# One-hots compared chunk by chunk in SBUF, 11 of 13 picks split, gathers released by VectorE, layer 1 with its weights loaded

## The edit

The one-hots of slots 1 to 12 are no longer made by one comparison of 2048 (2560) elements that reads the ids from PSUM and a table of row numbers: ScalarE copies the ids of a slot from PSUM to SBUF, less the first row of each partition, and VectorE compares that copy with the constants 0 to 7 (9), one instruction of 256 elements a chunk. Slot 0 keeps the old form. Slots 3 and 6 are split too. Gather k from 4 on waits for VectorE step k - 4, in place of the memsets between the gathers. The table loads are cut finer. Layer 1 loads its weights and streams `x`, so that its output is already turned: the transposes of `h1` and their copies go, and layer 2 comes in parts between the layer 1 products. The pair products (0, 1) now stand ahead of the last fill. ScalarE moves 6 in place of 7 blocks of tile 1, with the first part of its ReLU between them.

```diff
 NOH = 13
-SPLIT = (2, 4, 5, 7, 8, 9, 10, 11, 12)
+SPLIT = (2, 3, 4, 5, 6, 7, 8, 9, 10, 11, 12)
 NCH, NCH_BIG = 8, 10
...
 TURN_AFTER = ((3, 5, 7, 8), (9, 11, 13, 13))
-MOVES_BY_ACT = 7
+MOVES_BY_ACT = (7, 6)
 MOVES_BEFORE_PAIRS = 2
+MOVES_BEFORE_RELU = 4
 SPREAD_LATE = 1
...
 DENSE_WEIGHTS = (20, 21, 22)
-PACED = 26
+GATHERS_AHEAD = 4
 SEL_BY_POOL = 4
...
 PICK_AGAIN = 8
-TABLE_LOADS = ((0, 1), (1, 2), (2, 3), (3, 4), (4, 6), (6, 9), (9, 13))
+TABLE_LOADS = ((0, 1), (1, 2), (2, 3), (3, 4), (4, 6), (6, 8), (8, 10), (10, 12), (12, 13))
+ID_BUFS = 11
 LOADS_FIRST = 3
...
+    DVE_ORDER = [("onehot", i) for i in range(OH_BUFS)]
+    for i in SPLIT:
+        DVE_ORDER.append(("lo", i))
+        if OH_BUFS <= i + 2 < NOH:
+            DVE_ORDER.append(("onehot", i + 2))
...
         ident = sb("ident", [P, P])
-        row_of = sb("row_of", [P, NCH_BIG], I32)
+        row_of = sb("row_of", [P, NCH + 1], I32)
         idx = sb("idx", [P, U, F], I32)
...
         ids_r = sb("ids_r", [NOH, B], F32R)
+        ids_from_first = sb("ids_from_first", [P, ID_BUFS, B])
+        minus_first = sb("minus_first", [P, 2])
         sel = sb("sel", [NOH, NOH, P], F32R)
...
             "p (u k n) -> p u k n", u=U, k=NS)
-        h1_flat = tbl_raw[:, 0:2 * N1, :].rearrange("p (u k) d -> p u (k d)", u=U)
-        h1 = tbl_raw[:, 2 * N1:4 * N1, :].rearrange("p (u k) d -> p u k d", u=U)
+        h1 = tbl_raw[:, 0:2 * N1, :].rearrange("p (u k) d -> p u (k d)", u=U)
         h2 = sb("h2", [P, U, H2])
         y = sb("y", [P, U])
-        pause = h2[:].rearrange("p u n -> p (u n)")
         y_row = sb("y_row", [U, P])
...
         l1_out = [l1_bank, turn_bank[LATE_FILLS % TB]]
-        h1_turn = [gram_bank[0:HALVES], gram_bank[HALVES:]]
         l2_out = [fill_bank(len(FILLS) - U + u)[:, 0:H2] for u in range(U)]
...
         spread_bank = gram_bank + [l1_bank]
-        SPREADS = 2 * len(spread_bank)
+        SPREADS = 2 * len(spread_bank) - 1
+        def spread_pair(i):
+            return (i + 1) // 2
         def ids_everywhere(i):
-            return spread_bank[i // 2 % len(spread_bank)][:, i % 2 * B:(i % 2 + 1) * B]
+            if i == 0:
+                return spread_bank[0][:, 0:B]
+            at = (i - 1) % 2 * B
+            return spread_bank[1 + (spread_pair(i) - 1) % (len(spread_bank) - 1)][:, at:at + B]
         idx_landed = sem("idx_landed")
-        paused = sem("paused")
         ids_rows_landed = sem("ids_rows_landed")
...
         def _(pool):
             nc.gpsimd.iota(row_of[:, 0:NCH], pattern=[[1, NCH]], base=0, channel_multiplier=NCH).then_inc(row_of_made, 1)
-            more = NCH_BIG - NCH
-            nc.gpsimd.iota(row_of[:, NCH:], pattern=[[1, more]], base=P * NCH, channel_multiplier=more).then_inc(row_of_made, 1)
+            nc.gpsimd.iota(row_of[:, NCH:], pattern=[[1, 1]], base=0, channel_multiplier=NCH_BIG).then_inc(row_of_made, 1)
             nc.gpsimd.memset(ones[:], 1.0).then_inc(ones_made, 1)
...
                     nc.gpsimd.memset(x[:, u], 1.0).then_inc(x_set, 1)
-                elif 0 < k < PACED:
-                    n = pauses_before(k)
-                    if n:
-                        pool.wait_ge(paused, n)
-                    nc.gpsimd.memset(pause, 0.0).then_inc(paused, 1)
+                if k >= GATHERS_AHEAD:
+                    step, i = DVE_ORDER[k - GATHERS_AHEAD]
+                    if step == "onehot":
+                        pool.wait_ge(onehot_made, i + 1)
+                    else:
+                        pool.wait_ge(lo_made, SPLIT.index(i) + 1)
...
             def layer1_dense(u):
                 pe.wait_ge(w_dense_made, len(DENSE_WEIGHTS))
-                nc.tensor.matmul(l1_out[u][:], dense[:, u * P:(u + 1) * P], w_dense_sb[:, 0, :], start=True, stop=False)
+                nc.tensor.matmul(l1_out[u][:], sel[0:1, 1, :], sel[0:1, 0:N1, :].rearrange("p k n -> p (k n)"),
+                                 start=True, stop=False)
+                for k in range(N1):
+                    nc.tensor.matmul(l1_out[u][:, k * P:(k + 1) * P], w_dense_sb[:, 0, k * P:(k + 1) * P],
+                                     dense[:, u * P:(u + 1) * P], start=False, stop=False)
             def layer1_pairs(u):
                 pe.wait_ge(rest_landed, 16)
-                pe.wait_ge(moved_by_act, (u + 1) * MOVES_BY_ACT)
-                pe.wait_ge(moved_by_dve, (u + 1) * (len(MOVES) - MOVES_BY_ACT))
-                for c in range(CHUNKS):
-                    mm = nc.tensor.matmul(l1_out[u][:], x[:, u, c, :], w_pairs_sb[:, c, :],
-                                          start=False, stop=c == CHUNKS - 1)
+                pe.wait_ge(moved_by_act, sum(MOVES_BY_ACT[0:u + 1]))
+                pe.wait_ge(moved_by_dve, (u + 1) * len(MOVES) - sum(MOVES_BY_ACT[0:u + 1]))
+                for k in range(N1):
+                    at = slice(k * P, (k + 1) * P)
+                    for c in range(CHUNKS):
+                        mm = nc.tensor.matmul(l1_out[u][:, at], w_pairs_sb[:, c, at], x[:, u, c, :],
+                                              start=False, stop=k == N1 - 1 and c == CHUNKS - 1)
                 mm.then_inc(l1_made, 1)
-            def turn_h1(u):
-                for part in range(HALVES):
-                    pe.wait_ge(h1_flat_made, HALVES * u + part + 1)
-                    for k in range(part * N1 // 2, (part + 1) * N1 // 2):
-                        col = k * P - part * H1 // 2
-                        mm = nc.tensor.transpose(h1_turn[u][part][:, col:col + P], h1_flat[:, u, k * P:(k + 1) * P], ident[:])
-                    mm.then_inc(h1_turned, 1)
...
-            def layer2(u):
-                for k in range(N1):
-                    if k % (N1 // 2) == 0:
-                        pe.wait_ge(h1_made, HALVES * u + k // (N1 // 2) + 1)
-                    mm = nc.tensor.matmul(l2_out[u], h1[:, u, k, :], w2_sb[:, k, :], start=False, stop=k == N1 - 1)
-                mm.then_inc(l2_made, 1)
+            def layer2(u, part):
+                pe.wait_ge(h1_made, HALVES * u + part + 1)
+                for k in range(part * N1 // 2, (part + 1) * N1 // 2):
+                    mm = nc.tensor.matmul(l2_out[u], h1[:, u, k * P:(k + 1) * P], w2_sb[:, k, :], start=False, stop=k == N1 - 1)
+                if part == HALVES - 1:
+                    mm.then_inc(l2_made, 1)
             def spread(i):
...
                                       start=True, stop=True)
-                if i % 2 or i == NOH - 1:
+                if i % 2 == 0:
                     mm.then_inc(ids_spread, 1)
...
                 if FILLS[n] == ("pick", SPREAD_LATE):
-                    pe.wait_ge(onehot_made, -(-(NOH - SPREADS) // 2) * 2)
+                    pe.wait_ge(ids_copied, NOH - SPREADS)
                     for i in range(SPREADS, NOH):
...
+            pair_products(0, 1)
             fill(last)
-            pair_products(0, 1)
+            pe.wait_ge(bank_copied, len(FILLS) - 1)
+            layer2_bias(0)
             pe.wait_ge(bank_copied, len(FILLS))
             pair_products(1, 0)
-            layer2_bias(0)
             layer2_bias(1)
...
             layer1_pairs(0)
+            layer2(0, 0)
             layer1_pairs(1)
-            turn_h1(0)
-            turn_h1(1)
-            layer2(0)
-            layer2(1)
+            layer2(0, 1)
+            layer2(1, 0)
+            layer2(1, 1)
             pe.wait_ge(y_made, U)
...
+            def copy_ids(i):
+                act.wait_ge(ids_spread, spread_pair(i) + 1)
+                act.wait_ge(minus_first_made, 1)
+                if i > ID_BUFS:
+                    act.wait_ge(onehot_made, i - ID_BUFS + 1)
+                first = minus_first[:, 1:2] if i == BIG else minus_first[:, 0:1]
+                nc.scalar.activation(ids_from_first[:, i % ID_BUFS, :], ids_everywhere(i), ACT.Identity,
+                                     bias=first).then_inc(ids_copied, 1)
...
-            def relu1(u):
+            def relu1(u, part):
                 act.wait_ge(l1_made, u + 1)
-                for part in range(HALVES):
-                    at = slice(part * H1 // 2, (part + 1) * H1 // 2)
-                    nc.scalar.activation(h1_flat[:, u, at], l1_out[u][:, at], ACT.Relu).then_inc(h1_flat_made, 1)
+                at = slice(part * H1 // 2, (part + 1) * H1 // 2)
+                nc.scalar.activation(h1[:, u, at], l1_out[u][:, at], ACT.Relu).then_inc(h1_made, 1)
+            for i in range(1, SPREADS):
+                copy_ids(i)
             act.wait_ge(dense_landed, 16)
...
                 copy_fill(n)
+                if FILLS[n] == ("pick", SPREAD_LATE):
+                    for i in range(SPREADS, NOH):
+                        copy_ids(i)
             act.wait_ge(x_set, U)
...
             copy_fill(middle)
+            copy_pairs(0, 1)
             copy_fill(last)
-            copy_pairs(0, 1)
             move_some(0, 0, MOVES_BEFORE_PAIRS)
             copy_pairs(1, 0)
-            move_some(0, MOVES_BEFORE_PAIRS, MOVES_BY_ACT)
```

(64 more changed lines are left out.)

## The computation

```python
B, F, D = 2048, 26, 128                      # 12 tables of 1000 rows, 4 of 1250, 9 of 12500, 1 of 125000
e = jnp.stack([tbl_t[ids[:, t]] for t in range(26)], axis=1)      # (B, 26, 128)
sd = jnp.einsum('bfd,bd->bf', e, dense)
ss = jnp.einsum('bfd,bgd->bfg', e, e)
z = concat([dense, sd, ss[:, iu, ju]])       # the 325 pairs above the diagonal
h = concat([z, dense])                       # 607 columns
h = maximum(h @ W_top1 + b_top1, 0)          # 512
h = maximum(h @ W_top2 + b_top2, 0)          # 256
y = h @ W_top3                               # 1
```

## The kernel as it stood

| | |
|---|---|
| time, median of 3 (lowest to highest) | 76.14 us (75.67 to 76.20) |
| time of the profiled execution | 75.64 us |
| its span (slowest core; all cores 72.3 to 73.9) | 73.9 us |
| busy: PE / PEld / DVE / ACT / POOL | 64.8 / 54.0 / 51.2 / 31.7 / 43.2 us |
| HBM read | 10.93 MB |

### Profiler output for the unedited kernel

How to read it: one execution, slowest core, us unless ns; L and a number is a source line. 1 busy time by engine, 2 the same in 40 slices (tenths; PEclk the granted TensorE clock), 3 DMA queues, 4 the chain that set the end, 5 groups by cost and what they waited for, 6 DMA issues and landing times.

```text
span 73.9 us, 1590 instructions; the slowest of 8 cores (72.3 to 73.9 us)
## 1 busy us (share of the span) xinstructions
PE 64.8 (88%) x665; PEld 54.0 (73%) x665; DVE 51.2 (69%) x61; ACT 31.7 (43%) x55; POOL 43.2 (58%) x60
## 2 busy tenths in 40 slices
PE   2699999999999999999999399995699868599960
PEld 2589878887988999898989396683698632347820
DVE  0189999599899999999999994003219898207221
ACT  2910001900692985059998314305223949703000
POOL 5399999999899999889998999960000000000000
DMA  0959999998999999999830111111000000000000
GB/s 1 79 126 308 278 284 313 324 335 295 337 313 370 315 328 330 276 343 322 318 128 4 36 36 36 36 44 36 0 4 9 4 9 0 0 0 0 0 0 1
DMA packets 2454, 11.04 MB, mean 149 GB/s; under 512 B 735, under 2 KB 878, under 8 KB 1934
## 3 DMA queue, kind: packets, MB, share of 16 engines
q1 hardware_dynamic: 1588, 9.21, 40.2%
q0 software_dynamic: 832, 1.71, 9.0%
q10 hardware_dynamic: 26, 0.01, 0.1%
HBM read 10.93 MB, written 0.00 MB: 148 GB/s over the span
## 4 chain that ended last, share of the span: by engine, by line
POOL 54%; PE 14%; DMA 8%; DVE 8%; issue 7%; ACT 4%; POOLq 1%
POOL rows L345 35%; POOL h L337 15%; DMA rows<-in_tbl_dram,idx 5%; PE turn_bank L440 5%; DVE tbl_raw L600 4%; PE turn_bank L419 4%; POOL first_sb L328 3%; ACT x L547 3%; DMA idx<-in_ids_dram 3%; DVE x L626 3%; PE gram L391 3%; PE gram L429 2%; POOLq L159 1%; POOL x L332 1%; ACT tbl_raw L535 1%
## 5 line engine op out<-in xcount | busy, mean ns | idle before, releaser
L345 POOL DMA_INDIRECT rows<-in_tbl_dram,idx x26 | 27.6, 1060 | 5.2 <-issue 4.1
L586 DVE TENSOR_TENSOR onehot<-gram,row_of 128x2048 fp32r<-128x2048 f32 (+1 forms) x11 | 25.2, 2330 | 1.0 <-PE gram L444 1.0
L371 PE MATMUL turn_bank<-onehot,tbl_raw 128*128 128x256 f32 x68 | 17.1, 413 | 0.0
L371 PEld LDWEIGHTS turn_bank<-onehot,tbl_raw 128*128 128x128 f32 x68 | 14.1, 211 | 2.2
L378 PE MATMUL turn_bank<-onehot,tbl_hi 128*128 128x256 f32 x56 | 14.2, 293 | 1.2 <-DVE tbl_lo L594 1.2
L380 PE MATMUL turn_bank<-onehot,tbl_lo 128*128 128x256 f32 x56 | 13.6, 282 | 0.0
L507 ACT CAST tbl_hi<-tbl_raw 128x1024 fp32r<-128x1024 f32 x9 | 9.6, 1069 | 7.8 <-DMA tbl_raw<-in_packed_dram 7.8
L594 DVE TENSOR_TENSOR tbl_lo<-tbl_raw,tbl_hi 128x1024 fp32r<-128x1024 f32 x9 | 11.2, 1239 | 1.2 <-ACT tbl_hi L507 1.1
L378 PEld LDWEIGHTS turn_bank<-onehot,tbl_hi 128*128 128x128 f32 x56 | 10.6, 190 | 1.7 <-ACT slots L530 1.6
L337 POOL MEMSET h<- 128x512 f32 x20 | 10.8, 541 | 0.0
L380 PEld LDWEIGHTS turn_bank<-onehot,tbl_lo 128*128 128x128 f32 x56 | 10.7, 191 | 0.0
(11 more groups left out here) (57 smaller groups left out, 71.2 us busy)
## 6 DMA issues: line engine op xcount, KB each, us to landing
tbl_raw<-in_packed_dram SPq DMA_DIRECT2D x1, 2048.0 KB, 26.5
tbl_raw<-in_packed_dram SPq DMA_DIRECT2D x3, 512.0 KB, 9.9
tbl_raw<-in_packed_dram SPq DMA_DIRECT2D x1, 1536.0 KB, 19.6
rest_sb<-in_w_rest_dram SPq DMA_DIRECT2D x1, 1280.0 KB, 32.2
tbl_raw<-in_packed_dram SPq DMA_DIRECT2D x1, 1024.0 KB, 14.7
first_sb<-in_w_first_dram SPq DMA_DIRECT2D x1, 776.0 KB, 28.6
tbl_raw<-in_packed_dram SPq DMA_DIRECT2D x1, 640.0 KB, 8.2
rows<-in_tbl_dram,idx POOLq DMA_INDIRECT x26, 7.2
```

The source lines that it names most:

```text
L345: nc.gpsimd.indirect_dma_start(rows[u][:, n, :], None, tables[t], bass.IndirectOffsetOnAxis(ap=idx[:, u, t:t + 1], axis=0),).then_inc(rows ...
L371: mm = nc.tensor.matmul(bank[:, 0:B], table(i)[:, c, :], onehot[i % OH_BUFS][:, c, :].bitcast(F32), start=c == 0, stop=c == chunks - 1)
L586: nc.vector.tensor_tensor(onehot[i % OH_BUFS][:, 0:chunks], ids_everywhere(i).unsqueeze(1).to_broadcast([P, chunks, B]), row_of[:, 0:chunk ...
```

## Expected

Two queues feeding each other up to 52 us were taken to bound the kernel: GpSimd's gathers, with VectorE pacing the picks. Gathers and tail gave 76.1 - 3.8 - 1.7 = 70.6 us; for contention 70.9, range 68.8 to 74.6.

## On the chip

Run time went up by 1.5%.

| | before | after |
|---|---|---|
| time, median of 20 runs (lowest to highest) | 75.95 us (75.39 to 76.76) | 79.37 us (76.39 to 95.53) |
| time of the profiled execution | 75.64 us | 81.82 us |
| its span (slowest core; all cores) | 73.9 us (72.3 to 73.9) | 80.1 us (72.6 to 80.1) |
| busy PE / DVE / ACT / POOL | 64.8 / 51.2 / 31.7 / 43.2 us | 66.4 / 46.5 / 38.2 / 42.0 us |

The ratio of the times is 1.0146, 95% interval 1.0099 to 1.0192: slower by 1.5%. It compares only the executions in which no core was far behind its neighbours (five after, at 76.39 to 77.49 us); the other executions after were later still.

What follows compares the result with a forecast made beforehand.

Steps and rivals of the forecast that it cites:

- Cost of a one-hot: VectorE's eight-chunk one-hot: between at least 0.5 us and 2.64 at the old rate, middle 1.6 taken, against 2.20 before.
- VectorE 34 us in place of 41, so the picks end some 4 us earlier: VectorE's pick work: 2.2 + 12 x 1.6 + 11 x 1.14 = 34 us; with TensorE's saving, picks end some 4 us earlier.
- Splitting two more picks saves TensorE 3.2 us: TensorE's picks 3 and 6: split, they take 1.9 us each in place of 3.5 in f32, saving 2 x 1.6 us.
- Gathers 3.8 us earlier: GpSimd's gathers: three memsets gone (1.6 us), run-up about 2 us earlier, last lands near 48.3 us, 3.8 us gained.
- Tail (layer 1 of tile 1 and layer 2) 1.7 us: From 63.61 to 71.08 us: transposes, copies and half of tile 0's layer 2 leave, less a ReLU wait; 1.7 us gained.
- Gathers stalled behind one-hots: Rival: two-port VectorE operations lock GpSimd out of SBUF, gathers stall and give back up to 3 us, still no slower; 15%.
- "Slower" only if the comparisons kept the old rate: Strongest rival: short comparisons at the old rate, VectorE ends picks at 51 us in place of 45, time about 78 us; 8%.

## Afterwards

### Why the prediction failed

I forecast 70.9 us and faster with a chance of 0.88; the kernel became 1.5% slower. The main cause is that what VectorE saved on one-hots didn't come through to the pair products. The rest of the change gave VectorE two more low parts and put its last two picks and two longer dense parts in one row, and by itself, with the one-hots as before, it made the kernel slower: 78.3 us in place of 75.8. The new one-hots brought 2.0 us of this back on cores at full clock (73.7 us in the median in place of 75.7; before 73.2). So the gain of 5 us was missing there already.

The second cause is that the new one-hots disturb. With them 75 of 184 cores had a lowered clock and a median span of 75.8 us; with them alone taken out of the changed kernel, no core of 32 had a lowered clock or was far behind the others; put alone into the kernel before, they made it 85.2 us in place of 75.8. One way is seen in the traces: the short comparisons on VectorE and GpSimd's gathers and additions shut each other out. It is not the only one, as the end of this section says. Point by point:

- **Cost of a one-hot: nearly right.** I took 1.6 us as the middle between two bounds; it was 1.74 on a quiet core. By the Trainium skill, VectorE: DVE Perf Modes, Mode 2×_2P, a one-source fp32 operation in SBUF runs at twice the rate; the trace roughly agrees, with 0.22 us a comparison of 256 columns, where the old rate gave 0.33 (0.16 against 0.27 without the 0.06 of a start).
- **"VectorE 34 us in place of 41, so the picks end some 4 us earlier": wrong, this is the step that failed on every core.** The 34 us were a bare sum of VectorE's work (the two new low parts were in it), set against 41 us that hold its waits as well. On a quiet core it took 39.9 us in place of 41.4: beyond the sum came mainly 1.9 us of waiting for the first rounded table, 1.7 us since twelve one-hots cost 0.14 us more each than I took, and 1.4 us lost beside GpSimd. So its last low part ended 1.7 us earlier (43.4 against 45.1). The pair products behind the picks even started 1.6 us later (49.8 against 48.2): two picks came ready almost together and stood in one row with two dense parts, which take 1.5 us each in their new form, about 0.6 more apiece than before; the forecast had no term for either. Swapping one pair of VectorE's steps brought 1.3 us of this back, and with the new layers 1 and 2 alone in the kernel before, the dense parts put the pair products 1.2 us later.
- **Splitting two more picks saves TensorE 3.2 us: true of TensorE, but off the path.** VectorE paced the picks. With nine splits again the cores at full clock were 0.9 us shorter and the ratio to before was 0.995 (0.989 to 1.002), no clear difference.
- **Gathers 3.8 us earlier: right on quiet cores, worth little.** The last was issued at 44.5 in place of 48.4 us, and the wait for it went, but the second half of tile 0's pair products ended at 54.5 against 54.3 us, as the late picks had taken its place as the limit.
- **Tail (layer 1 of tile 1 and layer 2) 1.7 us: right in kind, 1.1 us in size.** The new layers 1 and 2 alone gave 74.9 us, ratio 0.986; this is after the dense parts have taken their 1.2 us.
- **Gathers stalled behind one-hots, "up to 3 us, 15%, still no slower": the rival came true, and it was priced wrongly.** I saw a delay of gathers only. In truth a single gather stood for 11.07 us and additions for over 6, and VectorE's one-hots took 2.8 to 3.5 us when GpSimd was the busy one. Behind the late rows TensorE waited 2.1 to 3.1 us and then ran at half clock for 3.4 us on two cores of the profile and for 6.8 us on the slowest. With eight cores and the slowest as the metric, what strikes two cores in five sets nearly every execution.
- **"Slower" only if the comparisons kept the old rate: wrong.** They went at the new rate, and the kernel was slower all the same.

Left open is how much of the second cause is exclusion. In the profile of the changed kernel two of five stretches at half clock have no long GpSimd instruction ahead of them: the 3.4 us gap that came first on the slowest core, and one of 2.5 us on core 3. There ScalarE and VectorE stood idle too, and the profile names no releaser on the core. With GpSimd's additions left out the time was 77.9 us and 11 of 32 cores still had a lowered clock; the one core with a gather of 8.33 us had a full clock and 73.5 us. With nine splits the one lowered core had been held up by ScalarE, whose copies of the ids came with the new one-hots. None of these falls happened with the old one-hots, so the new form is the cause of the late cores, but not by exclusion alone. Whether a kernel with all of the change and no GpSimd work beside the one-hots would reach 71 us wasn't tried.

### What to carry to other kernels

When an instruction of VectorE gets faster by another form, ask what else of the chip it occupies and who runs beside it: time the new form alone in the old kernel, beside the old neighbours. Sum an engine's work only between two waits; most of a saving ahead of a full buffer or a late load is gone, and the order in which the last pieces come decides how they queue on the next engine. On several cores judge a change by how often one core is struck, and not by the quiet ones.

### What the hardware showed that I had not expected

- The exclusion wasn't bounded by one instruction: a gather waited through three one-hots and five low parts in a row (11.07 us) and ended 0.8 us after VectorE fell idle. Which side loses differs: with memsets between the gathers it was VectorE (one-hots of 2.8 to 3.5 us in place of 1.70), with gathers released by VectorE's steps now and then GpSimd (11.07 us, where a free one took 0.94).
- TensorE's granted clock fell to 0.5 behind gaps of 1.6 to 3.4 us in these kernels, for 3.4 or 6.8 us, though not behind every such gap (one of 2.5 us, with the additions left out, and one of 2.1 us on core 2 of the changed kernel passed at 1.00); with the old one-hots, gaps of 1.2 to 1.3 us on the same engine left it at 1.00.
- Layer 1 of tile 1 by 24 products of 128 columns took 2.68 us, no more than six of 512 columns (2.81): loading the weights for each cost nothing that can be seen in this row.
